# The last tile of a fused mixture-of-experts kernel: output rows against transposed blocks

## The edit

Tile 1 of the last pass also accumulates as features x tokens. x1 and the bias of both tiles are added in PSUM, and both are turned by DVE and stored in pieces of 128 bytes, by SP and ACT. The last bank (tile 1, features 128 to 255) is kept in two halves of 256 tokens, the second in `aux_ps`; the last step takes tile 1 by feature half. The way of x1 through DRAM goes away, with one turn and one bias addition of each half.

```diff
-        LAST_ROWS = [(0, 2), (2, 1), (3, 1)]
+        LAST = [(0, 0, 0, T), (0, 1, 0, T), (1, 0, 0, T), (1, 1, 0, T // 2), (1, 1, T // 2, T)]
+        def last_parts(t, k):
+            return [(aux_ps if c0 else out_ps[t][k], c0, c1) for u, h, c0, c1 in LAST if (u, h) == (t, k)]
...
-        def store_last(engine, k):
+        def store_last(engine, n, *parts):
...
+            t, k, c0, c1 = LAST[n]
+            dst = out[1, t * T + c0:t * T + c1, :].rearrange("(j i) (k q c) -> i j k q c", i=Q, k=DK, q=NQ)
+            engine.wait_ge(y_back, 4 + n + 1)
+            for q in parts:
+                src = home[q * Q:(q + 1) * Q, DK * t + k, c0:c1].rearrange("i (j c) -> i j c", c=Q)
                 engine.dma_start(dst[:, :, k, q, :], src).then_inc(out_stored, 16)
...
-                if it == 45:
-                    turn_x1(0)
-                    turn_x1(1)
...
-                    load_x1()
...
-            store_last(sp, 0)
-            for i in range(len(LAST_ROWS) - 1):
-                store_rows(i)
+            store_last(sp, 0, 0, 1, 2, 3)
+            for n in range(2, len(LAST)):
+                store_last(sp, n, 0, 1)
...
-            def down_rows(s, blk, h):
...
+                if p == NP - 1:
+                    for ps, c0, c1 in last_parts(t, k):
+                        mm = product(ps[:, c0:c1], wd_hi[:, f, cols], wd_lo[:, f, cols], hid_hi[:, n, c0:c1],
+                                     hid_lo[:, n, c0:c1], start, stop)
+                        if s == NS - 1 and stop:
+                            mm.then_inc(last_done, 1)
...
+            def last_step():
+                s = NS - 1
+                for blk in ("11", "21"):
+                    down(s, blk, 0)
+                    down(s, blk, 1)
+                for k in range(DK):
+                    down(s, "22", k)
+                    down(s, "12", k)
...
-            store_last(act, 1)
-            act.wait_ge(y_done, len(LAST_ROWS))
-            act.dma_start(out_rows[:, 4 * TB * B - 1:4 * TB * B, :], nat_y[:, TB + 1, 3:4, :])\
-                .then_inc(out_stored, 16)
+            store_last(act, 1, 0, 1, 2, 3)
+            for n in range(2, len(LAST)):
+                store_last(act, n, 2, 3)
...
-                if it == 45:
-                    x1_turn(0)
-                    x1_turn(1)
+                if it in (45, 46):
+                    add_x1(1, it - 45)
...
-            y_last_turn(0)
-            y_last_turn(1)
-            for i in range(len(LAST_ROWS)):
-                add_rows(i)
+            for n in range(len(LAST)):
+                y_last_turn(n)
```

More of the change, by code:

```diff
@@ L164, in residual_moe_program @@
         held_dn = nc.dram_tensor("held_dn", [J, P, 2 * D], f32, kind="Internal").ap()
-        held_x1 = nc.dram_tensor("held_x1", [T, D], f32, kind="Internal").ap()
         held_rows = nc.dram_tensor("held_rows", [P, NF * (D - SHARED)], f32, kind="Internal").ap()
         nat_x = mix[:, :, :, :].rearrange("p t k n -> p t (k n)").rearrange("p t (j d) -> p t j d", d=D)
-        out_rows = out.rearrange("b (n p) d -> p (b n) d", p=P)
-        nat_y = stage_up[:, :, :, :].rearrange("p j s c -> p j (s c)").rearrange("p t (j d) -> p t j d", d=D)
         rows_v = stage_dn[:, 0:2, :].rearrange("p f d -> p (f d)").rearrange("p (f c) -> p f c", f=NF)
@@ L207, in residual_moe_program @@
         aux_ps = bank("aux_ps")
-        ROWS_PS = [(out_ps[1][0], 0), (out_ps[1][0], D), (out_ps[1][1], 0), (aux_ps, 0)]
-        LAST_ROWS = [(0, 2), (2, 1), (3, 1)]
+        LAST = [(0, 0, 0, T), (0, 1, 0, T), (1, 0, 0, T), (1, 1, 0, T // 2), (1, 1, T // 2, T)]
+        def last_parts(t, k):
+            return [(aux_ps if c0 else out_ps[t][k], c0, c1) for u, h, c0, c1 in LAST if (u, h) == (t, k)]
         x_loaded = [sem(f"x_loaded{t}") for t in range(2 * TB)]
@@ L270, in residual_moe_program @@
         mix_step = sem("mix_step")
[L271 to L274, removed]
         y_back = sem("y_back")
@@ L277, in residual_moe_program @@
         last_done = sem("last_done")
-        rows_done = sem("rows_done")
-        y_done = sem("y_done")
         GATE_STEPS = 5
@@ L565, in _ @@
                     store_blocks(3)
-            store_last(sp, 0)
-            for i in range(len(LAST_ROWS) - 1):
-                store_rows(i)
-            sp.wait_ge(out_stored, 16 * (6 * NQ + len(LAST_ROWS)))
+            store_last(sp, 0, 0, 1, 2, 3)
+            for n in range(2, len(LAST)):
+                store_last(sp, n, 0, 1)
+            sp.wait_ge(out_stored, 16 * (4 + len(LAST)) * NQ)
         @block.gpsimd
@@ L806, in down @@
                 c, t = BLOCK[blk]
-                if p == NP - 1 and t == 1:
-                    down_rows(s, blk, k)
-                    return
                 f = 2 * j + c
@@ L823, in down @@
                         pe.wait_ge(t_made[0], 3)
-                if p == NP - 1 and j == k + 1 and blk == "11":
-                    pe.wait_ge(x1_added, k + 1)
+                if p == NP - 1 and j == k + 1 and blk in ("11", "22"):
+                    pe.wait_ge(x1_added, 2 * k + t + 1 + (t == 1 and k == 1))
                 cols = slice(k * P, (k + 1) * P)
@@ L829, in down @@
                 stop = j == J - 1 and blk in ("21", "12")
[L830 to L834, removed]
+                if p == NP - 1:
[4 more added lines that the diff above has]
+                            mm.then_inc(last_done, 1)
+                else:
+                    mm = product(out_ps[t][k][:, :], wd_hi[:, f, cols], wd_lo[:, f, cols], hid_hi[:, n, :],
+                                 hid_lo[:, n, :], start, stop)
+                if k == DK - 1 and s < NS - 1:
                     mm.then_inc(down_done, 1)
@@ L908, in _ @@
                     last_operands(it)
+                    continue
+                if it == NS - 1:
+                    last_step()
                     continue
@@ L1048, in take_out @@
                 op.then_inc(out_taken[t], 1)
[L1050 to L1056, removed]
             def exp_of_logits(b):
@@ L1167, in _ @@
                     high(s, "21")
-                if it == 44:
-                    bias_x1(0)
-                    bias_x1(1)
                 if it == 1:
@@ L1254, in take_out, with add_x1, y_last_turn @@
                 op.then_inc(out_taken[t], 1)
[L1256 to L1263, removed]
-                    dve.wait_ge(mix_step, 4 * B)
[L1265 to L1282, removed]
+            def add_x1(t, k):
+                if (t, k) == (0, 0):
+                    dve.wait_ge(mix_step, 4 * B)
+                dve.wait_ge(down_done, used_count(J * (NP - 1) + k, "12" if t else "21"))
+                for ps, c0, c1 in last_parts(t, k):
+                    dve.scalar_tensor_tensor(out=ps[:, c0:c1], in0=ps[:, c0:c1], scalar=b2[:, 1, k:k + 1],
+                                             in1=mix[:, TB + t, k, c0:c1], op0=ALU.add, op1=ALU.add)\
+                        .then_inc(x1_added, 1)
+            def y_last_turn(n):
+                t, k, c0, c1 = LAST[n]
+                dve.wait_ge(last_done, n + 1)
+                ps = aux_ps if c0 else out_ps[t][k]
+                dve.transpose(home[:, DK * t + k, c0:c1], ps[:, c0:c1]).then_inc(y_back, 1)
             def pair_bias_steps():
@@ L1530, in _ @@
                 if it in (44, 45):
-                    add_x1(it - 44)
+                    add_x1(0, it - 44)
                 if j == J - 1 and PASSES[p][2] == "second":
```

## The program it belongs to

```python
# layer 0: three shared networks and two chosen experts, mixed by gates
s_i = relu(x @ share_wi[i]) @ share_wo[i]                        # i = 0, 1, 2
expert_out = out_a * wa + out_b * wb                             # two experts of each batch
x1 = x + expert_out * g0 + s0 * g1 + s1 * g2 + s2 * g3           # g: softmax of a gate net
# layer 1: one shared network, its last 64 outputs from an expert of each batch
h = gelu(x1 @ fc1_w.T + fc1_b)
out = x1 + concat([h @ fc2_w.T + fc2_b, h @ experts_w[i].T + experts_b[i]])
```

## Where the time went without the edit

| | |
|---|---|
| median of 3 runs | 508.97 us (508.79 to 509.22) |
| the profiled execution's own time | 510.65 us |
| its span in the profile | 508.9 us |
| PE busy | 503.2 us, 99% of the span |
| DVE, ACT, POOL busy | 349.0, 251.0, 213.7 us |
| PE clock granted in the 40 slices | 9 tenths or more in each |
| PE busy from 499.40 to 505.30 us (the last step) | 5.88 us of 5.90 |
| PE busy from 505.30 us to the end | 0.00 us of 3.60 |
| DMA share, data rate from 505.30 us to the end | 0.86, 207 GB/s |

### One profiled run, no edit

How to read it: one execution, slowest core, us unless ns; L and a number is a source line. 1 busy time by engine, 2 the same in 40 slices (tenths; PEclk the granted TensorE clock), 3 DMA queues, 4 the chain that set the end, 5 groups by cost and what they waited for, 6 DMA issues and landing times.

```text
span 508.9 us, 6913 instructions
## 1 busy us (share of the span) xinstructions
PE 503.2 (99%) x2257; PEld 416.2 (82%) x2257; DVE 349.0 (69%) x546; ACT 251.0 (49%) x429; POOL 213.7 (42%) x238
## 2 busy tenths in 40 slices
PE   8999999999999999999999999999999999999997
PEld 7787888888888888888888888888888888887886
DVE  2989675566666566566576656767767568897884
ACT  3755433633343444453443244355555467986642
POOL 2888034431005544554452001574776763575000
PEclk9999999999999999999999999999999999999999
DMA  7855201152232343333112013326442331000048
GB/s 243 171 162 171 84 21 43 41 119 68 68 101 73 79 158 73 94 100 89 63 41 60 3 41 126 114 73 202 131 130 75 106 128 60 0 1 1 1 83 166
DMA packets 77416, 45.31 MB, mean 89 GB/s; under 512 B 50500, under 2 KB 68932, under 8 KB 77380
## 3 DMA queue, kind: packets, MB, share of 16 engines
q1 hardware_dynamic: 74852, 44.21, 30.6%
q10 hardware_dynamic: 2528, 0.66, 0.6%
HBM read 31.47 MB, written 13.37 MB: 88 GB/s over the span
## 4 chain that ended last, share of the span: by engine, by line
PE 88%; DVE 1%; ACT 1%; POOL 1%; issue 0%; DVEq 0%
PE out_ps L703 15%; PE out_ps L704 15%; PE out_ps L705 15%; PE up_ps L703 14%; PE up_ps L704 13%; PE up_ps L705 13%; POOL x_lo L625 1%; PE out_ps L796 1%; PE out_ps L795 1%; PE out_ps L793 1%; DVE hid_lo L1236 1%; DVE up_ps L1225 0%; ACT up_ps L962 0%; ACT hid_hi L971 0%; DVE u L1225 0%
## 5 line engine op out<-in xcount | busy, mean ns | idle before, releaser
L969 ACT ACTIVATE hid_hi<-up_ps 128x512 fp32r<-128x512 f32 x159 | 95.3, 600 | 130.8 <-DVE up_ps L1225 99.1
L589 POOL TENSOR_TENSOR wu_lo<-stage_up,wu_hi 128x896 fp32r<-128x896 f32 x32 | 68.1, 2127 | 195.4 <-ACT wu_hi L979 195.3
L703 PE MATMUL out_ps<-hid_hi,wd_hi 128*128 128x512 f32 x368 | 143.7, 391 | 0.1
L704 PE MATMUL out_ps<-hid_lo,wd_hi 128*128 128x512 f32 x368 | 143.2, 389 | 0.0
L705 PE MATMUL out_ps<-hid_hi,wd_lo 128*128 128x512 f32 x368 | 143.2, 389 | 0.0
L1225 DVE TENSOR_TENSOR up_ps<-up_ps,u 128x512 f32<-128x512 f32 x141 | 98.3, 698 | 54.4 <-PE up_ps L705 50.4
L703 PE MATMUL up_ps<-x_hi,wu_hi 128*128 128x512 f32 x329 | 128.9, 392 | 0.5 <-POOL x_lo L625 0.2
L704 PE MATMUL up_ps<-x_lo,wu_hi 128*128 128x512 f32 x329 | 128.1, 389 | 0.0
L705 PE MATMUL up_ps<-x_hi,wu_lo 128*128 128x512 f32 x329 | 128.0, 389 | 0.0
L1233 DVE SCALAR_TENSOR_TENSOR hid_lo<-up_ps,hid_hi 128x512 fp32r<-128x512 f32 x159 | 108.5, 683 | 23.8 <-ACT hid_hi L969 23.8
L703 PEld LDWEIGHTS out_ps<-hid_hi,wd_hi 128*128 128x128 f32 x368 | 69.1, 188 | 14.8 <-POOL wd_lo L595 0.5
(11 more groups left out here) (141 smaller groups left out, 381.7 us busy)
## 6 DMA issues: line engine op xcount, KB each, us to landing
held_share<-spill SPq DMA_DIRECT2D x12, 512.0 KB, 2.8
stage_up<-in_L_cond_expert_wi_dram SPq DMA_DIRECT2D x32, 128.0 KB, 3.0
stage_dn<-in_L_cond_expert_wo_dram SPq DMA_DIRECT2D x16, 256.0 KB, 3.1
stage_dn<-in_L_cond_share_wo_dram SPq DMA_DIRECT2D x12, 256.0 KB, 4.3
back<-held_share SPq DMA_DIRECT2D x12, 256.0 KB, 3.8
stage_up<-in_L_cond_share_wi_dram SPq DMA_DIRECT2D x22, 128.0 KB, 3.7
spill<-held_share SPq DMA_DIRECT2D x6, 256.0 KB, 3.9
mix<-in_x_dram SPq DMA_DIRECT2D x4, 256.0 KB, 3.3
```

Source lines behind the costliest of these rows:

```text
L589: pool.tensor_tensor(wu_lo[:, j, :, :], stage_up[:, j, 1:8, :], wu_hi[:, j, :, :].bitcast(f32), ALU.subtract).then_inc(wu_ready, 1)
L703: pe.matmul(ps, hi_w, hi_m, start=start, stop=False, skip_group_check=True)
L704: pe.matmul(ps, hi_w, lo_m, start=False, stop=False, skip_group_check=True)
L969: act.activation(dst, src, ACT.Relu).then_inc(hi_done, 1)
```

## Expected

PE was taken to bound the kernel until about 505.3 us, then only the last stores; the issue limit, 509.7 to 510.0 us, with PE's 0.2 us already in the starts, gave 509.8 us, range 508.8 to 510.7.

## On the chip

About level: a run takes 0.34% more time than it did.

The changed kernel takes 510.79 us (median of 7 runs, 510.58 to 511.24); the kernel before, timed beside it, 509.01 us. The ratio is 1.0034, 95% interval 1.0023 to 1.0045: slower by 1.7 us, between 1.2 and 2.3.

What follows compares the result with a forecast made beforehand.

Steps and rivals of the forecast that it cites:

- PE saves some 0.2 us, and nothing before the tail stalls: Tile 1 matmuls: three of 512 columns replace six of 256, eight half blocks gain; DVE has slack, x1's DRAM way was hidden.
- The limit by the rate: Final stores: 1.05 MB from about 503.1 us, first 0.34 MB at some 170 GB/s, rest at 213; end about 509.4 us.
- The limit by the issues: ACT's final stores, at 0.51 or 0.38 us each: last begins near 507.2 us, lands 2.1 to 2.4 later; end 509.7 to 510.0.
- The issues are the longer: Tail: of the ends by rate (509.4 us) and by issues (509.7 to 510.0), the issues set the forecast, 509.8 us.
- both limits add: Tail: issues slow while queues are full, small stores cost 0.51 us, end near 510.4; slower by over 0.2% had chance 0.42.

## Review

### Why the prediction was wrong

The prediction gave 509.8 us (508.8 to 510.7), 0.8 us more than before; 510.79 us was measured, 1.7 to 1.8 us more. It was added up on the time axis of a profile whose span, 508.9 us, is close to the median of before by chance (spans lie 1.8 us under device times, and that execution was 1.7 us over the median), so the difference is what it forecast. The main cause of the loss is the rate and the late landing of the 128-byte pieces: with the same 20 stores and the same bytes in pieces of 1 to 2 KB, written to the output in another order, the ratio to before fell from 1.0034 to 1.0006, and the tail after PE's last matmul from 6.1 to 4.5 us. The count of stores is the smaller part: with both taken away, 8 stores of long pieces, the tail was 3.9 us and the ratio 0.9996.

- **PE saves some 0.2 us, and nothing before the tail stalls: right.** The last pass became 0.3 us shorter (six matmuls at 0.12 us less three at 0.23 us are 0.03 us for each half block, and not the 0.02 that the sum used); PE was busy for 38.92 of its last 38.95 us, and the way of x1 through DRAM gave back no visible time of its own.
- **The limit by the rate, 509.4 us: right in kind, mis-sized by 1.5 us.** The step was 1.05 MB in 5.3 us, the later part at 213 GB/s, and the end 1 us after the data. The data took 6.3 us, from 501.2 to 507.5 us: 213 GB/s held only until about 505 us, then it was some 170. The 213 had been read from a stretch in which before sent no more than 0.5 MB of such pieces. And the end came 1.5 us after the data, not 1.
- **The limit by the issues, 509.7 to 510.0 us: mis-sized by about 1 us.** The step priced the half-size stores at 0.38 us, from a single store with a pause before it. In a series they cost 0.51 to 0.56 us from start to start, hardly less than the full-size ones (0.52 to 0.59), so the last began 4.8 us after ACT's first and not 4.2, and it was 3.0 us to the end instead of 2.5 to 2.8, with the queues full ahead of it.
- **"The issues are the longer": this step failed.** It took the larger of two near limits, the issues, for the path that sets the end, and let the other go for nothing. Cutting the stores from 20 to 8, with the pieces as short as they were, shortened the tail by only half a microsecond; DMA kept on at 170 to 180 GB/s for 2.2 us after the last issue. In the tails the two costs add: the pieces 1.6 to 1.7 us, the count of stores about 0.6 us, each with or without the other (by the medians 1.4 to 1.8 and 0.3 to 0.6 us). The prediction named that both limits add as the way to a clear loss, at 510.4 us, and its size was short too.

The Trainium skill, "DMA: Bandwidth & Descriptors", section Specifications, gives 512 bytes as the least size of a transfer for the full rate. The traces agree in kind: 128-byte pieces went at 170 to 213 GB/s, rows of 1 KB at 375. Under "Latency and other measured facts" the same page says that the latency of HBM grows with its load; that fits landings of 1.6 to 1.7 us with half the bytes or with long pieces against 2.8 us with the queues full, though the runs don't separate the memory from the queue ahead of it: eight joined stores of long pieces took 2.1 to 2.7 us to land.

Left open: why 128-byte stores slow from 213 to about 170 GB/s within one burst. No run here isolates it. It isn't a fixed amount of data: by the sum of the slices some 0.67 MB had gone out at the drop in the changed kernel, some 0.47 MB with the stores joined. Nor is it one pattern of addresses: the joined stores wrote their pieces 256 bytes apart instead of 1 KB, and dropped to the same rate.

### What to carry to other kernels

Once compute is over, every store left costs time twice: its queue's issue, mostly about half a microsecond here and not in proportion to its size, and its pieces on the DMA engines. When two such limits come out within half a microsecond of each other, don't forecast the larger alone (here the sum was nearer), and take the rate from a stretch as long as the new one. A layout that saves 0.3 us of matmuls isn't worth 0.5 MB more of 128-byte stores at the end. Such stores held up nothing while PE had work: in the changed kernel PE was busy for 10.40 of 10.40 us from 489.0 to 499.4 us, while 0.98 MB of stores went out in pieces of 128 bytes.

### What the runs showed of the hardware that was not expected

- The issue of a store on SP or ACT has a price of its own. In a series: 516 ns (median on ACT) with 512 or 256 pieces of 128 bytes, 474 ns with half as many, 442 ns with 32 long pieces. The first of a series of ten takes 315 to 328 ns on SP and 365 to 367 ns on ACT.
- The rate of 128-byte stores isn't constant. It reached 205 to 217 GB/s at first and then dropped to 170 to 180 GB/s, at about 505 us in the changed kernel and already at about 504 us with the stores joined, the engines being just as busy.
- Joining stores moved the wait instead of removing it: ACT issued four stores within 3.9 us (0.41 to 0.92 us each) in place of ten in 5.3 us, but the time from issue to landing rose from 2.8 to 3.8 us.
